# Transformer block on eight cores: attention issued in pairs of groups, ScalarE's evictions and three mean matmuls moved

## The diff under test

Scores of two groups are issued in a row, then values and sums of two groups. On ScalarE a finished quarter's reciprocal and the evictions of the small matmuls come one exponential later in program order; the copies of a quarter's sums and values stay behind the exponential that they followed. The mean matmuls move to groups 60, 116 and 170. The number of buffers and what each one waits for are as before: scores of group g wait for exponential g-2, exponential g waits for the values of group g-3.

```diff
-MEAN_AT = (112, 165, 218)
+MEAN_AT = (60, 116, 170)
...
-            for gg in range(NG + LAG):
-                if gg < NG:
-                    scores(gg)
-                if gg >= LAG:
-                    weigh_values(gg - LAG)
-                    if gg - LAG in SMALL_AT:
-                        for n in SMALL_AT[gg - LAG]:
+
+            for g0 in range(0, NG + LAG, 2):
+                if g0 < NG:
+                    scores(g0)
+                    scores(g0 + 1)
+                if g0 >= LAG:
+                    weigh_values(g0 - LAG)
+                    weigh_values(g0 + 1 - LAG)
+                for gg in (g0 - LAG, g0 + 1 - LAG):
+                    if gg in SMALL_AT:
+                        for n in SMALL_AT[gg]:
                             small(n)
-                    if gg - LAG == FIRST_PROJ:
+                    if gg == FIRST_PROJ:
...
                 E.activation(rec[:], ps_den[:], AF.Ln, scale=1.0).then_inc(a_ln, 1)
                 E.activation(osb[:], ps_o[:], AF.Identity, scale=1.0).then_inc(a_osb, 1)
+
+            def reciprocal_of_sum(quarter):
                 E.wait_ge(a_ln, quarter + 1)
                 E.activation(rec[:], rec[:], AF.Exp, scale=-1.0).then_inc(a_rec, 1)
...
-            for gg in range(NG + LAG):
+            for gg in range(NG + LAG + 1):
                 if gg < NG:
                     exp_scores(gg)
-                if gg >= LAG and last_of_quarter(gg - LAG):
+                done = gg - LAG - 1
+                if done >= 0 and last_of_quarter(done):
+                    reciprocal_of_sum(quarter_of(done))
+                if done in SMALL_AT:
+                    for n in SMALL_AT[done]:
+                        keep_small(n)
+                if LAG <= gg < NG + LAG and last_of_quarter(gg - LAG):
                     take_output(quarter_of(gg - LAG))
-                if gg >= LAG and gg - LAG in SMALL_AT:
-                    for n in SMALL_AT[gg - LAG]:
-                        keep_small(n)
```

## What the kernel has to compute

```python
def attn(x, ...):                      # S = 2048, d = 1024, H = 16 heads of 64
    q, k, v = split(x @ W_w.T + W_b)
    attn = q @ k.T / sqrt(d)           # causal, plus bias rpb[rel_idx]
    w = softmax(attn)
    y = x + (w @ v) @ proj_w.T + proj_b
    return layernorm(y) * ln_g + ln_b

def ffn(x, ...):                       # INNER = 4096; weights become ternary:
    ternary(w): s = 1 / mean(abs(w));  clip(round(w * s), -1, 1) / s
    bitlinear(x, w) = int8_rounded_by_row(x) @ ternary(w).T
    return bitlinear(silu(bitlinear(x, w_gate)) * bitlinear(x, w_up), w_down)

x = x + layernorm(attn(layernorm(x)))
x = x + layernorm(ffn(layernorm(x)))
```

## Baseline

| | |
|---|---|
| time, median of three runs | 1343.06 us (1335.67 to 1344.76) |
| profiled execution | 1342.18 us, span 1340.5 us on the slowest core |
| TensorE matmul busy | 1219.7 us, 91% |
| VectorE busy | 800.1 us, 60% |
| ScalarE busy | 606.7 us, 45% |
| TensorE busy, 136 to 300 us | 157.49 of 164 us |
| TensorE busy, 300 to 480 us | 175.55 of 180 us |
| TensorE busy, 560 to 585 us | 12.04 of 25 us |
| TensorE busy, 630 to 1340 us | 682.12 of 710 us |

### One profiled run, no edit

The page is one execution under the profiler, slowest core; times in us unless marked ns, Lnnn a source line. Parts: engine busy times, 40 slices in busy tenths (PEclk is TensorE's granted clock), DMA queues, the critical chain, the costliest instruction groups (busy, mean ns, idle before and its releaser), DMA issues.

```text
span 1340.5 us, 24016 instructions; the slowest of 8 cores (1325.1 to 1340.5 us)
## 1 busy us (share of the span) xinstructions
PE 1219.7 (91%) x7997; PEld 499.2 (37%) x8070; DVE 800.1 (60%) x1118; ACT 606.7 (45%) x779; POOL 248.9 (19%) x388
## 2 busy tenths in 40 slices
PE   1777899999999999867999999999999999999974
PEld 0333333333333333222444444444444444444431
DVE  3563576619876676665665666566656665666530
ACT  1352688788888887813133223322333133313320
POOL 4221011102112012111022122212221222122102
PEclk9999999999999999978999999999999999999998
DMA  9899999928788898731555655564556555645554
GB/s 197 221 299 227 261 323 302 286 96 226 181 232 239 224 249 255 268 122 40 132 128 147 168 145 131 138 177 139 137 139 175 132 144 135 180 128 145 127 151 110
DMA packets 202823, 243.13 MB, mean 181 GB/s; under 512 B 92480, under 2 KB 166336, under 8 KB 202704
## 3 DMA queue, kind: packets, MB, share of 16 engines
q1 hardware_dynamic: 196128, 222.41, 59.9%
q0 software_dynamic: 5520, 14.99, 6.2%
q10 hardware_dynamic: 1056, 4.19, 1.0%
HBM read 212.38 MB, written 16.91 MB: 171 GB/s over the span
## 4 chain that ended last, share of the span: by engine, by line
PE 63%; DMA 17%; DVE 10%; issue 6%; ACT 3%; POOL 2%; DVEq 0%; POOLq 0%; ACTq 0%; SPq 0%
PE ps_dn L690 16%; PE ps_g L675 16%; PE ps_u L678 16%; DMA chunk<-wgT 5%; DMA chunk<-wdT 4%; DMA chunk<-wuT 4%; PE ps_pj L646 4%; DVE stage L782 3%; PE ps_sm L578 3%; DMA x_sb<-x 3%; DVE wg_sb L782 3%; PE ps_s L611 2%; PE ps_o L634 2%; PE ps_s L616 1%; PE ps_den L637 1%
## 5 line engine op out<-in xcount | busy, mean ns | idle before, releaser
L1026 ACT ACTIVATE p_sb<-ps_s 128x1024 bf16<-128x1024 f32 (+1 forms) x320 | 279.9, 901 | 45.8 <-PE ps_s L616 36.7
L675 PE MATMUL ps_g<-wg_sb,xq_fm 128*128 128x512 fp8e4 x1024 | 245.3, 383 | 22.1 <-DMA xq_fm<-xq_tm 20.4
L690 PE MATMUL ps_dn<-wd_sb,gq_fm 128*128 128x512 fp8e4 x1024 | 237.7, 381 | 15.3 <-ACT ob L1086 12.0
L678 PE MATMUL ps_u<-wu_sb,xq_fm 128*128 128x512 fp8e4 x1024 | 243.2, 381 | 0.0
L1074 ACT ACTIVATE g_act<-ps_g,rsg 128x512 bf16<-128x512 f32 x128 | 86.8, 682 | 295.8 <-PE ps_u L678 294.6
L873 DVE TENSOR_TENSOR gu<-g_act,ps_u 128x512 f32<-128x512 bf16 x128 | 87.4, 683 | 215.8 <-ACT g_act L1074 215.8
L675 PEld LDWEIGHTS ps_g<-wg_sb,xq_fm 128*128 128x128 bf16 x1024 | 100.5, 98 | 145.5 <-issue 28.3
L690 PEld LDWEIGHTS ps_dn<-wd_sb,gq_fm 128*128 128x128 bf16 x1024 | 100.1, 98 | 138.4 <-issue 20.0
L678 PEld LDWEIGHTS ps_u<-wu_sb,xq_fm 128*128 128x128 bf16 x1024 | 100.7, 98 | 122.4 <-issue 2.8
L611 PE MATMUL ps_s<-oT,k_sb 64*64 64x512 bf16 (+3 forms) x1280 | 121.0, 367 | 5.0 <-ACT p_sb L1026 2.0
L634 PE MATMUL ps_o<-p_sb,v_sb 128*64 128x512 bf16 (+3 forms) x640 | 119.8, 371 | 3.8 <-ACT osb L1033 3.8
(11 more groups left out here) (114 smaller groups left out, 1193.7 us busy)
## 6 DMA issues: line engine op xcount, KB each, us to landing
wd_sb<-wd_q SPq DMA_DIRECT2D x128, 512.0 KB, 4.3
chunk<-wgT SPq DMA_DIRECT2D x49, 512.0 KB, 8.5
chunk<-wdT SPq DMA_DIRECT2D x44, 512.0 KB, 6.2
chunk<-wuT SPq DMA_DIRECT2D x42, 512.0 KB, 6.8
chunk_more<-wuT SPq DMA_DIRECT2D x22, 512.0 KB, 19.8
chunk_more<-wdT SPq DMA_DIRECT2D x20, 512.0 KB, 18.8
x_sb<-x SPq DMA_DIRECT2D x16, 512.0 KB, 10.5
out<-ob SPq DMA_DIRECT2D x16, 512.0 KB, 3.0
```

The costliest lines, as they stand in the source:

```text
L675: E.matmul(ps_g[k % 2][:], xq_fm[:, t % 2, kc, :], wg_sb[:, kc, k * 512:(k + 1) * 512], start=(kc == 0), stop=(kc == 7))
L678: mm = E.matmul(ps_u[k % 2][:], xq_fm[:, t % 2, kc, :], wu_sb[:, kc, k * 512:(k + 1) * 512], start=(kc == 0), stop=(kc == 7))
L690: mm = E.matmul(ps_dn[:, fh * 512:(fh + 1) * 512], gq_fm[:, kc, :], wd_sb[:, pi % 4, kc - 4 * i, fh * 512:(fh + 1) * 512], start=(kc == 0) ...
L1026: E.activation(p_sb[:, gg % 3, :, 0:n], ps_s[gg % 2][:, :, 0:n], AF.Exp, scale=1.0).then_inc(a_exp, 1)
```

## On the chip

Change in run time: +1.5%.

The changed kernel took 1359.84 us (median of four runs, 1358.61 to 1360.56) against 1339.68 us for the kernel before, measured on the same chip (median of four runs, the three ahead and one more). The ratio is 1.0147, with a 95% interval of 1.0104 to 1.0191: slower by one to two per cent, inside the predicted range, on its slower side.

What follows compares the result with a forecast made beforehand. Attention was taken as bound by TensorE. Pairs save about 32 us of work, the ring gives back 50 us, so attention ends 20 us later; minus a 13 us wait makes +7 us: 1350 us, range 1320 to 1382 us.

Steps and rivals of the forecast that it cites:

- 7 us slower, because attention ends 20 us later and a wait of 12.9 us goes: Whole kernel: attention ends 20 us later, at about 588 us, the first FFN matmul's 12.9 us wait goes; +7 us, 1350 us.
- within 1% of before: Whole kernel's time: the outcome of a change under 1% either way, given chance 0.38.
- slower by over 1%: Whole kernel's time: the outcome of a slowdown above 1%, given chance 0.35.
- Pairs halve the changes between kinds of tile: 32 us of work goes.: TensorE in attention: pairs halve 640 changes of about 0.1 us each, removing about 32 us of work, not all as time.
- The ring through three buffers takes 2.55 us for two groups.: Attention's loop of exponential, scores, values and sums: 2.55 us for two groups, against 2.2 before and some 2.0 of work after.
- About 100 rounds pay 0.5 us, 50 us: Attention: about 100 of 160 rounds have no small matmul to hide the ring, giving back 50 us at 0.5 us each.
- The strongest way to a slower end: the late evictions, another 33 us.: ScalarE in attention: small matmuls' evictions delay the ring's exponential 0.6 us at some 56 places, another 33 us, 1383 us.
- Should the ring close faster, attention ends early.: Attention: if the ring closes faster than thought, attention ends early and the stream's 27 us are the limit, 1316 us.
- The early means take the 12.9 us wait away.: FFN start: the weight stream moves up 27.1 us, so TensorE's 12.9 us wait for the first row tile goes.
- the weight stream the next limit: Weight stream before the first row tile: its 27 us are the limit if attention ends early.
- the end at 1316 us: Whole kernel: the time if the ring closes faster and the stream's 27 us are the limit.

## Afterwards

### Why the prediction was right, and which of its terms were wrong

**The main cause.** Attention grew by 31.3 us, from 430.5 to 461.8 (by the median of the eight cores from 431.2 to 462.0). More than half of it is ScalarE's order: with only the 59 evictions of the small matmuls put back ahead of the next exponential, attention took 444.3 us, 17.5 us less, and the kernel 1.0018 of the time before instead of 1.0147. A small matmul keeps TensorE for 1.9 us, ScalarE finishes its two exponentials and runs dry. Evicted at once, the result is copied in that hole, under the scores that ScalarE waits for. Put behind the next exponential, the 0.7 us stand between two exponentials, and the scores of the next round (scores of two groups, then values and sums of two) wait 0.85 us instead of 0.28. It costs about three quarters as much without the pairs: attention took 448.1 us with the late order and one group at a time, 434.0 us with the early means alone, 14.2 us apart.

**The forecast: 7 us slower, because attention ends 20 us later and a wait of 12.9 us goes.** The measured medians differ by 20.2 us. The direction of both terms was right, the sizes were not, and the time fell into the range partly by luck, since two errors in attention's term lean against each other. The late evictions, 17.5 us, were left out of the sum. The pairs were charged some 20 us and cost 10.2: attention took 444.2 us with ScalarE's order put back, 434.0 us with the early means alone (444.6 and 432.0, 12.6 us, by the median of the cores). Taken together, attention came out 11 us longer than forecast. The outcome that was given the highest chance, within 1% of before, did not come; the next one, slower by over 1%, did.

**"Pairs halve the changes between kinds of tile: 32 us of work goes."** About right. A full round without waits takes 1.97 us, and two groups took 2.21 us before: 0.24 us for two changes fewer. A round with 512 and 384 columns takes 1.96 against 2.11 us, one with 256 and 128 columns 1.43 against 1.58. At 0.24 us in some 115 rounds and 0.15 in some 40 this makes about 34 us (an estimate). The Trainium skill's TensorEngine Tiling (Array Packing), under Key Properties, says that changing the tiling mode drains TensorE; this trace fits that with a cost of about 0.12 us a change in full rounds and 0.08 in the cut ones, though it doesn't show the drain itself.

**"The ring through three buffers takes 2.55 us for two groups."** The ring is the loop in which an exponential waits for the values that free one of three buffers `p_sb`, and the next scores and values wait for an exponential. One turn takes 2.45 us in the trace; the mechanism and the size of one turn were right. **"About 100 rounds pay 0.5 us, 50 us"** came near in its total and had the cause wrong. With ScalarE's order put back the pairs cost 10.2 us net, so the 34 us saved and 10 us more, some 44 us, came back as waits (an estimate). But the ring of three buffers accounts for only 10.4 us of them: that is what a fourth buffer gave back there (444.2 to 433.8 us of attention), and 8.2 us with the late order. The other waits stayed with the ring open.

**"The strongest way to a slower end: the late evictions, another 33 us."** The right mechanism in the wrong place: it belonged in the sum, at about half that size. The prediction priced 0.6 us at 56 places; one such place costs 0.57 us (0.85 against 0.28), but over all of them attention lost 17.5 us. And it needs neither the ring nor the pairs: with a fourth buffer the waits behind evictions stayed at 41.3 us, and without pairs the late order still cost 14.2 us.

**"Should the ring close faster, attention ends early."** It doesn't. With the ring opened by a fourth buffer and ScalarE's order put back, attention took 433.8 us, against 434.0 with neither pairs nor the new order: the roughly 34 us saved on changes all came back as waits for exponentials. Idle time of 35 us is shown for them, 23.5 of it in the second round after a small matmul. The trace points to the two buffers that scores are written to: ScalarE runs dry while TensorE does the values of two groups. That is read from the trace and not shown by a run: a third score buffer was not tried, and ScalarE's own work is a rival, since two exponentials in a row take 1.96 us of a round's 1.97.

**"The early means take the 12.9 us wait away."** The wait went (the first FFN matmul follows the last sums within 0.2 us), but it was worth less than 12.9 us: the means alone gave 0.9941 of the time (0.9918 to 0.9965), about 8 us. The 12.9 us were read on the slowest core of one execution, and the other cores waited 2.9 to 9.5 us there. Nor was the weight stream the next limit. VectorE came to the first row tile 53 us earlier (at 498.5 us instead of 551.1), about twice the 27.1 us that it had waited for the mean; the rest is not explained. There it waits 70.3 us for the first row tile's constants, whose loads are issued only after the seventh head pair. So the end at 1316 us was not to be had by these means: in the kernel with the fourth buffer and ScalarE's order put back, the fastest with pairs, the first row tile was there at about 566.5 us, 2.3 us ahead of the FFN.

VectorE's first instruction for the first row tile, before and in the changed kernel, and the changed kernel's wait (136 to 600 us):

```profile
551.13 0.81 DVE L914 TENSOR_SCALAR yb<-xr,rsx,nbx 128x1024 f32<-128x1024 f32 x1
```

```profile
568.78 0.81 DVE L918 TENSOR_SCALAR yb<-xr,rsx,nbx 128x1024 f32<-128x1024 f32 x1 [70.29 <-DMA b_bc<-lnb_row]
```

```profile
DVE yb L918 <- DMA b_bc<-lnb_row: 70.3, 1, 70.3
```

In one sum, each step on top of the last, on the slowest cores: early means +3.5 us of attention, pairs +10.2, ScalarE's order +17.6, together +31.3. By the median of the eight cores it is +0.8, +12.6 and +17.4, together +30.8, so the early means do not lengthen attention. From that the wait for the first row tile goes, and the FFN starts some 19 us later.

### What to carry to other kernels

Where two engines hand buffers to each other in program order, look for the holes that the other engine leaves, and put evictions into them: the same 0.7 us copy is nearly free in a hole (the round's wait is 0.28 us with it) and costs most of its length between two instructions of the chain. Before issuing work in pairs, follow every kind of buffer between the two engines once around its ring, not only the first that comes to mind: opening one leaves the waits of the next. An engine that saves time on its own work gains nothing when its partner's buffers give it the same time back as waits.

### What was not expected of the hardware

A wait in TensorE's rows understates what a round loses. In the changed kernel's rounds that wait for one of the three exponential buffers, 0.28 us of idle time is shown for each, while the round takes 2.45 us instead of 1.97, a loss of 0.48 us: the two passes of the scores, each shown 0.41 us long, start 0.22 us apart, so the length of the last one covers part of the gap. The Trainium skill's Perfetto Trace Analysis, under Tensor Engine Instruction (MATMUL, LD_WEIGHTS), says that TensorE's end times are estimated from the instruction's size and a delay of SBUF. This trace doesn't test that; it shows that starts give the 0.48 us and the reported ends 0.28. Costs of such rounds are best read from start to start.
